# Moving two dt_lo to VectorE, the third sequence's gathers behind u_lo, and completing the first in_proj tile early

## The chip, the cores and the metric

The kernel runs on one Trainium2 chip, on 8 cores that do the same work on different data and exchange nothing. Each core has TensorE (PE), VectorE (DVE), ScalarE (ACT) and GpSimd (POOL), each with an in-order queue of its own, and SyncE (SP), which here only issues DMAs. The metric is the device time of the slowest core, in microseconds; lower is better.

## The reference

For 32 sequences of 512 tokens (4 sequences on a core):

```python
h = table[x] * keep_mask[x]                      # embedding, 256 wide
n = layernorm(h)
u, res = split(n @ in_proj_w.T)                  # 512 and 256 wide
u = causal_conv4(u) + conv_b                     # depthwise, 4 taps
delta = softplus(u @ dt_proj_w.T + dt_proj_b)
g = u * sigmoid(delta)
y = scan(state = 0.9 * state + 0.1 * g)          # along the tokens
h = h + y @ out_proj_w.T + res
out = h + mx_quantized_linear(layernorm(h))      # FP6 blocks of 32
```

## The kernel before

A core works through its four sequences s = 0..3, each 512 tokens by 256, in a hand-written software pipeline. There is no planner: each engine's program is a list of calls in the order of the source, and an engine executes its list strictly in order. Engines meet only at semaphores (`wait_ge` and `then_inc`), so a call that waits holds back all that stands behind it in the same list. The lists stand at L422 to L492 (GpSimd), L629 to L742 (ScalarE), L971 to L1096 (VectorE), L1412 to L1500 (TensorE) and L274 to L304 (SyncE).

A matrix product at full precision is made of three products of rounded halves: hi times hi, lo times hi and hi times lo, where x_hi is x rounded to a shorter format (a ScalarE copy) and x_lo = x - x_hi (a subtraction on GpSimd or VectorE). So each operand of a product has a hi and a lo part with a semaphore for each.

The steps of a sequence, with the engine that does them:

- `gather(s, chunks)` (GpSimd, L325): an indirect DMA for each of the four chunks of 128 tokens. `gathered[s][0]` counts chunks 0 and 1, `gathered[s][1]` chunks 2 and 3; both chunks of a half must have landed before its reader goes on.
- `mask_rows(s, chunks)` (ScalarE, L522): multiplies by the mask. Statistics of the layernorm: `statistics1` on VectorE for the first two sequences (L814), ScalarE sums for the others. Then `moments1` or `mean1`/`variance1` and `inverse_root1` on GpSimd (L348 to L366, a power and small products), and `normalise1` on ScalarE (L538, four chunks).
- `transpose_n1` (TensorE, L1132), `split_nT` on ScalarE (nT_hi, L561) and on VectorE (nT_lo, L842).
- `in_proj(s, m)` (TensorE, L1207 to L1214) into four PSUM tiles m = 0..3. For the first sequence it is cut into two halves of the tokens: `first_in_proj_hi(part, m)` (L1173, L1176: in_hi and in_lo times nT_hi) and `first_in_proj_lo(part, m)` (L1182: in_hi times nT_lo), which signals `u_psum[m]` after the second half.
- `first_tap` (ScalarE, L568), then three taps of `convolve` for each tile m (VectorE, L853), giving u; `split_u` on ScalarE (u_hi, L575) and GpSimd (u_lo, L373).
- `dt_proj` (TensorE, L1229, L1230, L1235): for each k the products with u_hi wait for `u_hi_ready[k]` and, in the first sequence, for dt_lo of that k; the products with u_lo wait for `u_lo_ready[k]`.
- `tanh` (ScalarE, L580), `gate` (VectorE, L862) giving g, `split_g` on ScalarE (g_hi, L586) and GpSimd (g_lo, L379), `out_proj` (TensorE, L1300 to L1304), `scan` (VectorE, L882), `merge` (TensorE, L1320 to L1341), and then the quantised linear layer.

The weights are prepared on the way. `in_proj_lo(k)` is VectorE's subtraction for the first projection (L755), `dt_proj_hi(k)` a ScalarE copy (L503) and `dt_proj_lo(k)` a GpSimd subtraction of 128 by 512 (L337). SyncE loads out_wT, ffn_w and the bias once `gathered[1][1]` is complete (L282). `weight_neighbours` on VectorE (L770 to L787) quantises ffn_w, and stands in VectorE's list between the first sequence's convolution and `split_nT(1)`; `compare_weight` (L792 to L795) stands before `gate(1, 0)`.

The second sequence's part of TensorE's list is in_proj(1), out_proj(0), dt_proj(1, (0, 1), all k), merge(0), transpose_n1(2), the rest of dt_proj(1), in_proj(2). In GpSimd's list u_lo of the second sequence (`split_u(1, m)`) stands behind `split_g(0, 3)`, with `variance1(2)` and `inverse_root1(2)` between m = 1 and m = 2. ScalarE's list around the first sequence's end is:

```python
            out_proj_hi()
            split_nT(1)
            mask_rows(2, range(0, 2))
            tanh(0, 0)
            tanh(0, 1)
            split_g(0, 0)
            first_tap(1, 0)
            tanh(0, 2)
```

Of the kernel before, what the change touches and what calls it, by code (L numbers as in the profile page):

```python
# [28 lines left out]
ALU = mybir.AluOpType  # L29
# [3 lines left out]
P = 128  # L33
# [19 lines left out]
def lm_tower_kernel(nc, x, table, in_wT, small, dt_wT, out_wT, ffn_w, ffn_b, out):  # L53
# [14 lines left out]
    with ExitStack() as ctx:  # L68
# [6 lines left out]
        def sem(name):  # L75
            return ctx.enter_context(nc.semaphore(name))
# [70 lines left out]
        zeroed, ident_ready, const_ready, gate_b_ready = (  # L147
            sem(n) for n in ("zeroed", "ident_ready", "const_ready", "gate_b_ready"))
        in_hi_ready, in_lo_ready = sems("in_hi_ready", KD), sems("in_lo_ready", KD)
        dt_hi_ready, dt_lo_ready = sem("dt_hi_ready"), sem("dt_lo_ready")  # L150
        ow_hi_ready, ow_lo_ready = sem("ow_hi_ready"), sem("ow_lo_ready")

        ffn_step, ffn_turned, ffn_hi_ready, ffn_copied, ffn_lo_ready = (
# [39 lines left out]
        def half_span(half):  # L193
            return slice(half * C // 2, (half + 1) * C // 2)
# [34 lines left out]
        def u_psum_tile(s, m):  # L229

            return psO_tiles[:, m - 2, :] if s < 2 and m >= 2 else psU[:, m % 2, :]
# [75 lines left out]
        def _(pool):  # L307
# [13 lines left out]
            def gather(s, chunks):  # L321
                for c in chunks:
                    at = bass.IndirectOffsetOnAxis(ap=ids[:, s, c:c + 1], axis=0)
                    done = first_gathered[c] if s == 0 else gathered[s][c // (C // 2)]
                    pool.indirect_dma_start(out=rows[:, s, c, :], out_offset=None, in_=table,  # L325
                                            in_offset=at).then_inc(done, 16)
# [6 lines left out]
                pool.tensor_tensor(nmr1[:, cs], nm1[:, cs], rstd1[:, cs], ALU.mult).then_inc(first_nmr, 1)  # L333

            def dt_proj_lo(k):
                pool.wait_ge(dt_hi_ready, k + 1)
                pool.tensor_tensor(dt_lo[:, k, :], dt_stage[:, k, :], f32(dt_hi[:, k, :]),  # L337
                                   ALU.subtract).then_inc(dt_lo_ready, 1)

            def linear_lo():  # L340
                pool.wait_ge(ffn_hi_ready, 1)
# [27 lines left out]
            def split_u(s, m):  # L369
                pool.wait_ge(u_hi_ready[m], s + 1)  # L370
                if m == 0 and s > 0:
                    pool.wait_ge(z_psum[M - 1], s)
                pool.tensor_tensor(u_lo[:, m, :], u[:, m, :], f32(u_hi[:, m, :]), ALU.subtract).then_inc(u_lo_ready[m], 1)  # L373
# [53 lines left out]
            first_inverse_root(1)  # L427
            pool.wait_ge(first_n1, 2)
            gather(1, range(0, C))
            dt_proj_lo(0)  # L430
            dt_proj_lo(1)
            gather(2, range(0, 1))

            split_u(0, 0)
            gather(2, range(1, 2))
            split_u(0, 1)
            dt_proj_lo(2)
            moments1()
            inverse_root1(1)
            split_u(0, 2)  # L440
            dt_proj_lo(3)
            split_u(0, 3)
            gather(2, range(2, C))
            gather(3, range(0, 2))
            split_g(0, 0)
            split_g(0, 1)
            split_g(0, 2)
# [1 line left out]

            split_g(0, 3)  # L450
            split_u(1, 0)
            split_u(1, 1)
            variance1(2)
            inverse_root1(2)
# [40 lines left out]
        def _(act):  # L495
# [19 lines left out]
            def mask_rows(s, chunks=range(C)):  # L515

                for c in chunks:
                    if s == 0:
                        act.wait_ge(first_gathered[c], 16)
                    elif c % (C // 2) == 0:  # L520
                        act.wait_ge(gathered[s][c // (C // 2)], 16 * C // 2)
                    masked = act.activation(h[:, s, c, :], h[:, s, c, :], ACT.Copy, scale=keep[:, s, c],  # L522
                                            accum_out=None if s < 2 else sum1[:, c:c + 1])
                    if c == C - 1:
                        masked.then_inc(h_ready, 1)
                    elif s < 2:
                        masked.then_inc(h_chunk, 1)
# [49 lines left out]
            def tanh(s, m):  # L577
                act.wait_ge(z_psum[m], s + 1)
                z = z_psum_tile(m)
                act.activation(z, z, ACT.Tanh, bias=gate_b[:, m:m + 1], scale=0.5).then_inc(tanh_ready[m], 1)  # L580

            def split_g(s, m):
                act.wait_ge(gated[m], s + 1)
                if m == 0 and s > 0:
                    act.wait_ge(y_psum[1], s)
                act.activation(g_hi[:, m, :], g[:, m, :], ACT.Copy).then_inc(g_hi_ready[m], 1)  # L586
# [68 lines left out]
            split_u(0, 3)  # L655
            out_proj_hi()
            split_nT(1)
            mask_rows(2, range(0, 2))
            tanh(0, 0)
            tanh(0, 1)  # L660
            split_g(0, 0)
            first_tap(1, 0)
            tanh(0, 2)
# [81 lines left out]
        def _(dve):  # L745
# [7 lines left out]
            def in_proj_lo(k):  # L753
                dve.wait_ge(in_hi_ready[k], 1)
                dve.tensor_tensor(in_lo[:, k, :], in_stage[:, k, :], f32(in_hi[:, k, :]),  # L755
                                  ALU.subtract).then_inc(in_lo_ready[k], 1)

            def out_proj_lo():
                dve.wait_ge(ow_hi_ready, 1)
# [69 lines left out]
            def normalise_first(c, parts):  # L829
                dve.wait_ge(first_rstd, parts)  # L830
                dve.tensor_scalar(n1[:, c, :], h[:, 0, c, :], mv1[:, c, 0:1], rstd1[:, c:c + 1], ALU.subtract,
                                  ALU.mult).then_inc(first_n1, 1)

            def first_split_nT(part):
                t = first_tokens(part)
                dve.wait_ge(first_nT_hi, part + 1)
                dve.tensor_tensor(nT_lo[:, 0, :, t], first_psum(part)[:, :, t], f32(nT_hi[:, 0, :, t]),
                                  ALU.subtract).then_inc(first_nT_lo, 1)
# [6 lines left out]
            def convolve(s, *order):  # L845

                taps_done = [0] * M
                done = (tap3_done, tap2_done, tap1_done, u_ready)
                for m in order:
                    taps_done[m] += 1  # L850
                    back = taps_done[m]
                    dve.wait_ge(done[back - 1][m], s + 1)
                    dve.scalar_tensor_tensor(u[:, m, back:T], u_psum_tile(s, m)[:, 0:T - back],  # L853
                                             conv_w[:, m, TAPS - 1 - back:TAPS - back], u[:, m, back:T],
                                             ALU.mult, ALU.add).then_inc(done[back][m], 1)
# [117 lines left out]
            for part in range(2):  # L973
                statistics1(0, first_part(part), first_stats)
                variance1(first_part(part), first_stats, first_aggr, first_var, part + 1)
                if part == 0:
                    dve.wait_ge(small_loaded, 16)
                    dve.tensor_scalar(gate_b[:], dt_b, 0.5, -0.5 * math.log(2.0), ALU.mult,
                                      ALU.add).then_inc(gate_b_ready, 1)
                    normalise_first(0, 1)  # L980
            in_proj_lo(1)
            normalise_first(2, 2)
            first_split_nT(0)
            first_split_nT(1)

            convolve(0, 0, 0, 0)
            convolve(0, 1, 1, 1)
            statistics1(1, half_span(0), None)
            convolve(0, 2, 2, 2)
            statistics1(1, half_span(1), bn1_done)  # L990
            dve.wait_ge(n1_ready, 1)
            variance1(span(None), bn1_done, aggr1_done, None, 1)
# [106 lines left out]
        def _(pe):  # L1099
# [67 lines left out]

            def first_in_proj_hi(part, m):
                t, o = first_tokens(part), slice(m * P, (m + 1) * P)
                tile = u_psum_tile(0, m)  # L1170
                pe.wait_ge(first_nT_hi, part + 1)
                for k in range(KD):
                    pe.matmul(tile[:, t], in_hi[:, k, o], nT_hi[:, 0, k, t], start=(part == 0 and k == 0), stop=False)  # L1173
                for k in range(KD):
                    pe.wait_ge(in_lo_ready[k], 1)
                    pe.matmul(tile[:, t], in_lo[:, k, o], nT_hi[:, 0, k, t], start=False, stop=False)  # L1176

            def first_in_proj_lo(part, m):
                t, o = first_tokens(part), slice(m * P, (m + 1) * P)
# [42 lines left out]

            def dt_hi_products(s, m, k):
                o = slice(m * P, (m + 1) * P)
                if s == 0:
                    pe.wait_ge(dt_lo_ready, k + 1)
                if m == 0:
                    pe.wait_ge(u_hi_ready[k], s + 1)
                pe.matmul(z_psum_tile(m), dt_hi[:, k, o], u_hi[:, k, :], start=(k == 0), stop=False)  # L1229
                pe.matmul(z_psum_tile(m), dt_lo[:, k, o], u_hi[:, k, :], start=False, stop=False)  # L1230
# [183 lines left out]
            keep_clock(psZ[:, 0, 0:P], WARM_UP)  # L1414
            first_to_channels(0)
            keep_clock(psZ[:, 0, 0:P], 2)
            first_in_proj_hi(0, 0)
            first_in_proj_hi(0, 1)
            first_to_channels(1)
            first_in_proj_hi(0, 2)  # L1420
            first_in_proj_hi(0, 3)
            for m in range(M):
                first_in_proj_lo(0, m)
                first_in_proj_hi(1, m)
                first_in_proj_lo(1, m)
            pe.wait_ge(first_nT_lo, 2)
            dt_proj(0, range(M), (0,))
# [117 lines left out]
```

## Time and profile before

| | |
|---|---|
| median of 3 runs | 154.51 us (154.46 to 155.98) |
| the profiled execution | 154.63 us |
| its span on the slowest core (core 4) | 152.8 us; the cores lie between 151.9 and 152.8 |
| around the span | 1.8 us |
| busy in the span | PE 89%, DVE 77%, POOL 59%, ACT 55% |
| granted TensorE clock | 1.0 (2.4 GHz) in all 40 slices |

The span runs from the first to the last instruction of a core. All times in the sections below count from its start. A timeline row gives start, duration, engine, line, operation, output and inputs, and how many instructions are merged; the brackets hold the idle time ahead of it on its engine and what ended it. In a row that merges several instructions, they overlap by some 0.1 us.

### The profile page before, as it was taken

To read this page: it belongs to the slowest core of one execution; us is meant where nothing else is said; L and a number is where in the kernel's file an instruction comes from. 1 tells how busy PE (TensorE), PEld (TensorE's weight loads), DVE (VectorE), ACT (ScalarE), POOL (GpSimd) and SP (SyncE) were. 2 spreads that over 40 slices of the span, in tenths; PEclk is the share of its full clock that TensorE was granted. 3 is DMA by queue.
4 is the path that set the end of the run, shared out by engine and by line. 5 is a ranking of instruction groups with operands and counts; after the bars stand their busy time and mean duration, and the time that the engine had idled before them with its cause. 6 is when DMAs were issued, how large, how long until landed. Compare 5 with 4: busy or idle time off the path is not lost.

```text
span 152.8 us, 2225 instructions; the slowest of 8 cores (151.9 to 152.8 us)
## 1 busy us (share of the span) xinstructions
PE 135.9 (89%) x792; PEld 116.7 (76%) x792; DVE 117.9 (77%) x202; ACT 83.9 (55%) x162; POOL 90.7 (59%) x104
## 2 busy tenths in 40 slices
PE   0097967988999999999999899999999989999892
PEld 0095965865878899888789688887999989999571
DVE  0156399999799988999999744899999255997932
ACT  3254778198899773489853259353332495005530
POOL 5754799997999951939984603649346085040260
PEclk9999999999999999999999999999999999999999
DMA  5758226601300020000000000000300000030016
GB/s 42 239 123 218 64 76 176 126 14 48 89 2 2 0 73 0 0 0 0 0 4 0 0 0 0 0 4 0 137 0 0 4 0 2 4 137 0 2 55 219
DMA packets 5035, 7.12 MB, mean 47 GB/s; under 512 B 800, under 2 KB 3744, under 8 KB 5024
## 3 DMA queue, kind: packets, MB, share of 16 engines
q1 hardware_dynamic: 4112, 4.86, 11.3%
q0 software_dynamic: 768, 2.11, 5.7%
q8 instruction: 6, 0.10, 0.3%
q14 instruction: 5, 0.04, 0.1%
q10 hardware_dynamic: 144, 0.01, 0.1%
HBM read 4.88 MB, written 2.10 MB: 46 GB/s over the span
## 4 chain that ended last, share of the span: by engine, by line
PE 58%; DVE 17%; DMA 11%; POOL 6%; issue 4%; ACT 3%; SPq 0%; DVEq 0%
DMA rows<-table,ids 5%; DMA h<-ffn_w 5%; DVE u L853 4%; POOL rows L325 4%; PE psT L1301 2%; PE psT L1300 2%; PE psT L1304 2%; PE psU L1207 2%; PE psZ L1404 2%; PE psU L1214 2%; PE psU L1208 2%; PE psO L1404 2%; PE psO L1320 2%; PE psO L1321 2%; PE psO L1322 2%
## 5 line engine op out<-in xcount | busy, mean ns | idle before, releaser
L853 DVE SCALAR_TENSOR_TENSOR u<-psU,smalls,u 128x511 f32<-128x511 f32 (+2 forms) x36 | 25.8, 744 | 2.5 <-ACT u L568 1.9
L373 POOL TENSOR_TENSOR u_lo<-u,u_hi 128x512 fp32r<-128x512 f32 x16 | 21.7, 1363 | 7.4 <-ACT u_hi L575 7.2
L379 POOL TENSOR_TENSOR g_lo<-g,g_hi 128x512 fp32r<-128x512 f32 x12 | 15.8, 1334 | 12.4 <-ACT g_hi L586 12.3
L325 POOL DMA_INDIRECT rows<-table,ids x16 | 17.3, 1081 | 5.4 <-issue 3.7
L575 ACT ACTIVATE u_hi<-u 128x512 fp32r<-128x512 f32 x16 | 10.0, 629 | 12.5 <-DVE u L853 12.2
L568 ACT ACTIVATE u<-psU,smalls 128x512 f32<-128x512 f32 x12 | 9.2, 776 | 6.9 <-PE psU L1214 6.5
L1104 PE MATMUL psZ<-ident 128*128 128x128 f32 x20 | 4.4, 398 | 8.0 <-DMA rows<-table,ids 8.0
L1229 PE MATMUL psZ<-u_hi,dt_hi 128*128 128x512 f32 x24 | 9.8, 406 | 1.2 <-ACT u_hi L575 1.2
L1104 PEld LDWEIGHTS psZ<-ident 128*128 128x128 f32 x20 | 4.0, 303 | 7.9 <-issue 7.9
L538 ACT ACTIVATE n<-rows,nmr,rstd 128x256 f32<-128x256 f32 x14 | 7.4, 590 | 4.6 <-POOL nmr L366 3.5
L1229 PE MATMUL psT<-u_hi,dt_hi 128*128 128x512 f32 x24 | 9.7, 403 | 0.0
L1235 PE MATMUL psZ<-u_lo,dt_hi 128*128 128x512 f32 x24 | 8.1, 404 | 1.7 <-POOL u_lo L373 1.7
L1300 PE MATMUL psT<-g_hi,ow_hi 128*128 128x512 f32 x24 | 9.6, 400 | 0.0
L1320 PE MATMUL psO<-in_hi,nT_hi 128*128 128x256 f32 x32 | 9.5, 298 | 0.0
L1301 PE MATMUL psT<-g_hi,ow_lo 128*128 128x512 f32 x24 | 9.5, 396 | 0.0
L1230 PE MATMUL psT<-u_hi,dt_lo 128*128 128x512 f32 x24 | 9.5, 396 | 0.0
L1304 PE MATMUL psT<-g_lo,ow_hi 128*128 128x512 f32 x24 | 9.5, 396 | 0.0
L1230 PE MATMUL psZ<-u_hi,dt_lo 128*128 128x512 f32 x24 | 9.5, 396 | 0.0
L522 ACT ACTIVATE rows<-rows 128x256 f32<-128x256 f32 x16 | 7.8, 502 | 2.8 <-DMA rows<-table,ids 2.8
L403 POOL TENSOR_TENSOR rstd<-ve,neg_half 128x2 f32<-128x2 f32 x2 | 2.3, 1150 | 11.4 <-DVE ve L923 11.4
L1321 PE MATMUL psO<-in_lo,nT_hi 128*128 128x256 f32 x32 | 9.0, 282 | 0.0
L1322 PE MATMUL psO<-in_hi,nT_lo 128*128 128x256 f32 x32 | 9.0, 281 | 0.0
(204 smaller groups left out, 448.6 us busy)
## 6 DMA issues: line engine op xcount, KB each, us to landing
dt_stage<-dt_wT SPq DMA_DIRECT2D x4, 256.0 KB, 3.5
out<-h SPq DMA_DIRECT2D x2, 512.0 KB, 3.2
g<-in_wT SPq DMA_DIRECT2D x2, 384.0 KB, 5.4
ow_stage<-out_wT SPq DMA_DIRECT2D x1, 512.0 KB, 6.5
out<-h SPq DMA_DIRECT2D x2, 256.0 KB, 2.4
rows<-table,ids POOLq DMA_INDIRECT x16, 3.2
h<-ffn_w SPq DMA_DIRECT2D x1, 256.0 KB, 7.3
out<-dt_stage SPq DMA_DIRECT2D x1, 256.0 KB, 2.7
```

What stands on the lines that cost most here:

```text
L325: pool.indirect_dma_start(out=rows[:, s, c, :], out_offset=None, in_=table, in_offset=at).then_inc(done, 16)
L373: pool.tensor_tensor(u_lo[:, m, :], u[:, m, :], f32(u_hi[:, m, :]), ALU.subtract).then_inc(u_lo_ready[m], 1)
L379: pool.tensor_tensor(g_lo[:, m, :], g[:, m, :], f32(g_hi[:, m, :]), ALU.subtract).then_inc(g_lo_ready[m], 1)
L853: dve.scalar_tensor_tensor(u[:, m, back:T], u_psum_tile(s, m)[:, 0:T - back], conv_w[:, m, TAPS - 1 - back:TAPS - back], u[:, m, back:T], ...
L1229: pe.matmul(z_psum_tile(m), dt_hi[:, k, o], u_hi[:, k, :], start=(k == 0), stop=False)
L1230: pe.matmul(z_psum_tile(m), dt_lo[:, k, o], u_hi[:, k, :], start=False, stop=False)
L1300: pe.matmul(psT[:, d, :], ow_hi[:, k, o], g_hi[:, k, :], start=(k == 0), stop=False)
L1301: pe.matmul(psT[:, d, :], ow_lo[:, k, o], g_hi[:, k, :], start=False, stop=False)
L1304: ins = pe.matmul(psT[:, d, :], ow_hi[:, k, o], g_lo[:, k, :], start=False, stop=(k == M - 1))
L1320: pe.matmul(psO[:, c, :], nT_hi[:, s % 2, k, t], in_hi[:, k, RES], start=(start and k == 0), stop=False)
L1321: pe.matmul(psO[:, c, :], nT_hi[:, s % 2, k, t], in_lo[:, k, RES], start=False, stop=False)
L1322: ins = pe.matmul(psO[:, c, :], nT_lo[:, s % 2, k, t], in_hi[:, k, RES], start=False, stop=(stop and k == KD - 1))
```

## The change

Two of the four dt_lo (k = 0, 1) go from GpSimd to VectorE, into the place ahead of the first convolution, with a semaphore for each engine. In GpSimd's list the four gathers of the third sequence (s = 2) stand together behind u_lo of the first sequence, and the first two gathers of the fourth sequence (s = 3) behind `split_u(1, 0)`; `split_u(0, 2)` stands ahead of `moments1`. ScalarE masks the first half of the third sequence behind `tanh(0, 1)`. On VectorE `normalise_first(2, 2)` goes ahead of `in_proj_lo(1)`, and the third tile's convolution ahead of the second sequence's first statistics. On TensorE the products of the first in_proj are reordered: those of in_hi and nT_hi of the first half for all four tiles come first, the ones with in_lo later, and tiles 2 and 3 get theirs inside the loop of tiles 0 and 1.

```diff
@@ GpSimd's list
             gather(1, range(0, C))
-            dt_proj_lo(0)
-            dt_proj_lo(1)
-            gather(2, range(0, 1))
 
             split_u(0, 0)
-            gather(2, range(1, 2))
+            dt_proj_lo(2)
             split_u(0, 1)
-            dt_proj_lo(2)
+            split_u(0, 2)
             moments1()
             inverse_root1(1)
-            split_u(0, 2)
             dt_proj_lo(3)
             split_u(0, 3)
-            gather(2, range(2, C))
-            gather(3, range(0, 2))
+            gather(2, range(0, C))
             split_g(0, 0)
             split_g(0, 1)
             split_g(0, 2)
...
             split_g(0, 3)
             split_u(1, 0)
+            gather(3, range(0, 2))
             split_u(1, 1)
             variance1(2)
             inverse_root1(2)
@@ ScalarE's list
             split_nT(1)
-            mask_rows(2, range(0, 2))
             tanh(0, 0)
             tanh(0, 1)
+            mask_rows(2, range(0, 2))
             split_g(0, 0)
@@ VectorE
+            def dt_proj_lo(k):
+                dve.wait_ge(dt_hi_ready, k + 1)
+                dve.tensor_tensor(dt_lo[:, k, :], dt_stage[:, k, :], f32(dt_hi[:, k, :]),
+                                  ALU.subtract).then_inc(dt_lo_by_dve, 1)
...
+            normalise_first(2, 2)
             in_proj_lo(1)
-            normalise_first(2, 2)
             first_split_nT(0)
             first_split_nT(1)
+            dt_proj_lo(0)
+            dt_proj_lo(1)
 
             convolve(0, 0, 0, 0)
             convolve(0, 1, 1, 1)
+            convolve(0, 2, 2, 2)
             statistics1(1, half_span(0), None)
-            convolve(0, 2, 2, 2)
             statistics1(1, half_span(1), bn1_done)
@@ TensorE
             def dt_hi_products(s, m, k):
                 o = slice(m * P, (m + 1) * P)
-                if s == 0:
-                    pe.wait_ge(dt_lo_ready, k + 1)
+                if s == 0 and k < 2:
+                    pe.wait_ge(dt_lo_by_dve, k + 1)
+                elif s == 0:
+                    pe.wait_ge(dt_lo_by_pool, k - 1)
...
-            first_in_proj_hi(0, 0)
-            first_in_proj_hi(0, 1)
+            for m in range(M):
+                first_in_proj_hi(0, m)
             first_to_channels(1)
-            first_in_proj_hi(0, 2)
-            first_in_proj_hi(0, 3)
+            first_in_proj_lo_weight(0, 0)
+            first_in_proj_lo_weight(0, 1)
             for m in range(M):
                 first_in_proj_lo(0, m)
                 first_in_proj_hi(1, m)
+                first_in_proj_lo_weight(1, m)
+                if m < 2:
+                    first_in_proj_lo_weight(0, m + 2)
                 first_in_proj_lo(1, m)
```

In the changed kernel `first_in_proj_hi(part, m)` holds only the two products of in_hi and nT_hi, and `first_in_proj_lo_weight(part, m)` the two of in_lo and nT_hi, with the wait for in_lo.

## Rows read from the trace of the kernel before

**Rows 1.** The page: the chain that ended last, shares by engine.

```profile
PE 58%; DVE 17%; DMA 11%; POOL 6%; issue 4%; ACT 3%; SPq 0%; DVEq 0%
```

**Rows 2.** The chain in order of time (start, length, what), 13 to 70 us.

```profile
22.69 7.29 DMA h<-ffn_w
...
36.29 1.14 DVE nT_lo L842
...
37.57 0.47 PE psU L1207
...
66.36 0.66 ACT u L568
```

**Rows 3.** Windows: stretch, length; busy PE, PEld, DVE, ACT, POOL; clock, DMA share, GB/s.

```profile
40.60:53.20 12.60, 12.60 (x56) 10.12 (x55) 12.38 (x17) 11.49 (x27) 11.86 (x13) 1.00 0.04 12
```

**Rows 4.** TensorE's timeline: the second sequence's products with u_lo, k = 1, 2, 3.

```profile
51.23 0.63 PE L1235 MATMUL psZ<-u_lo,dt_hi 128*128 128x512 f32 x2
...
52.63 0.63 PE L1235 MATMUL psZ<-u_lo,dt_hi 128*128 128x512 f32 x2
...
54.04 0.62 PE L1235 MATMUL psZ<-u_lo,dt_hi 128*128 128x512 f32 x2
```

**Rows 5.** GpSimd's timeline, 10 to 55 us.

```profile
10.41 0.73 POOL L331 TENSOR_TENSOR rstd<-ve,neg_half 128x2 f32<-128x2 f32 x1 [1.56 <-DVE ve L827]
...
13.55 1.34 POOL L331 TENSOR_TENSOR rstd<-ve,neg_half 128x2 f32<-128x2 f32 x1 [2.13 <-DVE ve L827]
...
20.42 2.52 POOL L337 TENSOR_TENSOR dt_lo<-dt_stage,dt_hi 128x512 fp32r<-128x512 f32 x2
...
33.42 1.47 POOL L373 TENSOR_TENSOR u_lo<-u,u_hi 128x512 fp32r<-128x512 f32 x1 [0.23 <-ACT u_hi L575]
...
36.37 0.94 POOL L325 DMA_INDIRECT rows<-table,ids  x1 [0.30 <-issue]
...
40.59 3.81 POOL L379 TENSOR_TENSOR g_lo<-g,g_hi 128x512 fp32r<-128x512 f32 x3
...
46.23 2.56 POOL L373 TENSOR_TENSOR u_lo<-u,u_hi 128x512 fp32r<-128x512 f32 x2
49.06 0.20 POOL L353 TENSOR_TENSOR ve<-square,eps 128x4 f32<-128x4 f32 x1 [0.27 <-ACT n L533]
...
50.62 2.55 POOL L373 TENSOR_TENSOR u_lo<-u,u_hi 128x512 fp32r<-128x512 f32 x2
53.34 1.29 POOL L325 DMA_INDIRECT rows<-table,ids  x1 [0.17 <-issue]
```

**Rows 6.** VectorE's timeline, 19 to 55 us.

```profile
19.15 4.54 DVE L853 SCALAR_TENSOR_TENSOR u<-psU,smalls,u 128x511 f32<-128x511 f32 x6 [1.50 <-ACT u L568]
...
30.72 1.24 DVE L773 TENSOR_SCALAR bscale<-amax 128x16 f32<-128x16 f32 x1
...
52.70 1.02 DVE L792 TENSOR_TENSOR linear_copy<-xd,h 128x512 f32<-128x512 f32 x1
53.64 0.68 DVE L793 TENSOR_TENSOR xT<-xd,h 128x512 f32<-128x512 f32 x1
```

**Rows 7.** ScalarE's timeline, 30 to 45 us.

```profile
30.74 2.08 ACT L538 ACTIVATE n<-rows,nmr,rstd 128x256 f32<-128x256 f32 x4 [3.51 <-POOL nmr L366]
...
36.20 1.24 ACT L580 ACTIVATE psZ<-psZ,gate_b 128x512 f32<-128x512 f32 x2
...
39.25 0.78 ACT L568 ACTIVATE u<-psU,smalls 128x512 f32<-128x512 f32 x1 [0.56 <-PE psU L1214]
39.93 0.65 ACT L580 ACTIVATE psT<-psT,gate_b 128x512 f32<-128x512 f32 x1
...
44.28 0.62 ACT L586 ACTIVATE g_hi<-g 128x512 fp32r<-128x512 f32 x1
```

**Rows 8.** The mask's line: count, duration in ns (minimum, median, maximum), forms.

```profile
L522 ACT ACTIVATE rows<-rows x16: 493/501/511, 7.8 to 63.2; 128x256 f32<-128x256 f32 x16
```

**Rows 9.** The gather's line: from issue to landing, all sixteen.

```profile
DMA to landing us min/median/max: 2.8/3.2/7.5
```

More of the change, by code:

```diff
@@ L149, in lm_tower_kernel @@
         in_hi_ready, in_lo_ready = sems("in_hi_ready", KD), sems("in_lo_ready", KD)
-        dt_hi_ready, dt_lo_ready = sem("dt_hi_ready"), sem("dt_lo_ready")
+        dt_hi_ready, dt_lo_by_dve, dt_lo_by_pool = (sem(n) for n in ("dt_hi_ready", "dt_lo_by_dve", "dt_lo_by_pool"))
         ow_hi_ready, ow_lo_ready = sem("ow_hi_ready"), sem("ow_lo_ready")
@@ L337, in dt_proj_lo @@
                 pool.tensor_tensor(dt_lo[:, k, :], dt_stage[:, k, :], f32(dt_hi[:, k, :]),
-                                   ALU.subtract).then_inc(dt_lo_ready, 1)
+                                   ALU.subtract).then_inc(dt_lo_by_pool, 1)
             def linear_lo():
@@ L1169, in first_in_proj_hi, with first_in_proj_lo_weight @@
                 t, o = first_tokens(part), slice(m * P, (m + 1) * P)
-                tile = u_psum_tile(0, m)
                 pe.wait_ge(first_nT_hi, part + 1)
                 for k in range(KD):
-                    pe.matmul(tile[:, t], in_hi[:, k, o], nT_hi[:, 0, k, t], start=(part == 0 and k == 0), stop=False)
+                    pe.matmul(u_psum_tile(0, m)[:, t], in_hi[:, k, o], nT_hi[:, 0, k, t], start=(part == 0 and k == 0),
+                              stop=False)
+            def first_in_proj_lo_weight(part, m):
+                t, o = first_tokens(part), slice(m * P, (m + 1) * P)
                 for k in range(KD):
                     pe.wait_ge(in_lo_ready[k], 1)
-                    pe.matmul(tile[:, t], in_lo[:, k, o], nT_hi[:, 0, k, t], start=False, stop=False)
+                    pe.matmul(u_psum_tile(0, m)[:, t], in_lo[:, k, o], nT_hi[:, 0, k, t], start=False, stop=False)
             def first_in_proj_lo(part, m):
```

## The prediction

> **What bounds the kernel now.** Start with the chain that ended last. Its shares [rows 1] say that TensorE carries most of the time, but a share is a mean over stages, so read the same chain in order of time [rows 2]. Up to 37.57 us it runs through the load of ffn_w, VectorE's weight work and nT_lo. From 37.57 to 66.36 us every piece of it is a TensorE product, without a wait, and there ScalarE's tap of the third sequence takes over. So two things are to be asked of the change. How much sooner does TensorE begin in_proj(1)? And does it still find its operands ready until 66.36? What is lost or won at its end reaches the end of the kernel, since the chain behind is not edited.
>
> Next take the windows over 40.6 to 53.2 us [rows 3]: TensorE is busy 12.60 of 12.60 us, GpSimd 11.86. GpSimd is nearly full exactly where it makes u_lo of the second sequence. TensorE's products with that u_lo start at 51.23 (k = 1), 52.63 (k = 2) and 54.04 (k = 3) [rows 4]. GpSimd finished these u_lo at 48.79, halfway of 50.62 to 53.17, so 51.90, and 53.17 [rows 5]. The slack is 2.4, 0.7 and 0.9 us. That is the narrow place; anything over 0.9 us put into GpSimd's list ahead of it is felt.
>
> **The front end.** normalise_first goes ahead of in_proj_lo(1), which leaves VectorE idle while GpSimd takes the power: it took 1.34 us the second time, beside in_proj_lo(1), and 0.73 the first time, beside little [rows 5]. So n1 may come 0.61 sooner, at most; in_proj_lo(1) now runs behind it, and TensorE has eight products ahead of its transposes as before. The bounds for the first convolution are 0 and 0.61 sooner; I take 0.2, near the lower end, as both of those stand in the way. It then starts at 18.95.
>
> Two dt_lo on VectorE: the same operation at the same size with both inputs in SBUF took 0.68 [rows 6], so up to 1.36 us. VectorE was idle 1.50 us ahead of its first convolution [rows 6], 1.3 with the 0.2 taken off, and overlapping neighbours fit into that. I cost them at nothing; without that cover they cost 1.3. GpSimd loses 2.52 us of work [rows 5], but not of time: its next call waits for u_hi(0), which comes after three taps. VectorE's reordered calls do the same work. Three tiles of three taps at 4.54 / 2 = 2.27 us [rows 6] end at 18.95 + 6.8 = 25.76; u_hi(2) takes 0.62 (the same copy in [rows 7]), and is there at 26.4. Ahead of it GpSimd has u_lo(0), dt_lo(2) and u_lo(1), 1.28 each, each behind its own ScalarE copy, until about 26.5; that covers the moved dt_lo(2). u_lo(2) ends at 27.75. The statistics are done by then. Moments to nmr are 1.56 (49.06 to 50.62, [rows 5]) and one small product of 0.2, so n1 starts on ScalarE at 29.45 against 30.74 [rows 7]. It takes 2.08, u_hi(3) follows to 32.1, and u_lo(3) ends at 33.4, or up to 33.9 if it waits for VectorE's casts; before it took 1.47 and ended at 34.89 [rows 5].
>
> ScalarE went from n1 (30.74) to the first tanh (36.20) without a wait, 5.46 us [rows 7]; two masks of 0.5 [rows 8] leave that stretch, so nT_hi is done at 29.45 + 5.46 - 1.0 = 33.9. VectorE then needs 1.14 for nT_lo and TensorE 0.14 more [rows 2]. That gives 35.2 as the earliest start of in_proj(1). VectorE's weight work lies between: its operation of 128 by 16 elements took 1.24 us beside GpSimd's u_lo [rows 6], and how much of such waiting goes is open. If all stays, the start is as before, 37.57. I take 35.6, near the lower end, as GpSimd idles in part of that stretch. **The front end gains 2.0 us (0 to 2.4).**
>
> SyncE's queue passes nothing: its wait for gathered[1][1] and the loads behind it stand as before, with no gather of s = 2 beside them. The load landed just as VectorE came to it (22.69 + 7.29 = 29.98, [rows 2]), and VectorE comes 0.3 earlier; if the load doesn't, that 0.3 is lost, which the next part hides.
>
> **What takes the gain back on ScalarE.** The gathers of s = 2 begin 0.17 behind u_lo(3), at 33.6 to 34.1. One holds GpSimd 0.94 and the next comes 0.30 later [rows 5], so the second starts at 34.8 to 35.3. The shortest time from issue to landing is 2.8 [rows 9]: 37.6 to 38.1, and I take 37.9. ScalarE's mask of that half now stands behind tanh(0, 1), which is done early: TensorE has the last u_lo at 33.4 to 33.9, needs 0.5 more, and two tanh take 1.24 [rows 7], so ScalarE stands at 35.65 and waits 2.2 us in its in-order queue. Behind it are g_hi(0), the tap of in_proj(1) and the next tanh, so VectorE's gates and convolutions too. Masks until 38.9, a copy and a tap of 0.55 and 0.7: the third tanh starts at 40.15, against 39.93 before [rows 7]. The gain is gone on ScalarE and VectorE. From that tanh to g_hi(3) the list is unchanged (39.93 to 44.28 and 0.62, [rows 7]), so g_hi(3) is ready at 45.1.
>
> **What adds time on GpSimd.** g_lo(3) from 45.15 to 46.4 (1.28), u_lo(0) of the second sequence to 47.7. Then come the two gathers of s = 3, two at 0.94 with 0.17 and 0.30 ahead: 2.35 us, to 50.05. Before, gathers stood ahead of 40.59, and what they delayed there (g_lo) was not yet needed. Queued behind them: u_lo(1) to 51.35 (48.79 before), variance and root 1.56, u_lo(2) to 54.2 (51.9), u_lo(3) to 55.5 (53.17). For these TensorE waits; it takes k = 2 at 54.3, then 0.47 for it and 0.94 for the hi products of k = 3, and k = 3 starts at 55.7 against 54.04 [rows 4]: +1.7 us. The masks that read the gathers of s = 3 come later still and hide their landing.
>
> A second cost is contention. VectorE's compare_weight has three operations with two inputs in SBUF, the first at 52.70, and it lengthened to 1.02 beside u_lo [rows 6]; the gather behind that took 1.29 instead of 0.94 [rows 5]. In the changed order they meet u_lo(2) and u_lo(3). Bounds: nothing, if GpSimd is always first, and 3 x 0.68 = 2.0. I take 0.5, near what the nearest row (0.35 on a gather) shows. By the Trainium skill (SBUF — State Buffer, Who interferes with whom), a VectorE instruction with two SBUF inputs and a GpSimd instruction that reads SBUF exclude each other, and the one that starts first holds the shared ports for its whole length. By that rule each of the three could hold u_lo in turn and the sum would be +3.7. The trace agrees for the first (1.02), but the second ran at 0.68 while the gather was in progress.
>
> **Sum.** +1.7 + 0.5 = +2.2 us at the end of dt_proj(1), and from there the chain as before. The front end's 2.0 is not in the sum: it turns into waiting of TensorE for g_lo and u_lo. The profiled execution took 154.63 (span 152.8, 1.8 around it), 0.1 over the median of 154.51. 154.51 + 2.2 = **156.7 us**.
>
> **Rivals.** *GpSimd is on time, and nothing changes.* If the gathers land by about 36, ScalarE doesn't wait, and GpSimd works without a gap from 38.7 (33.9, 0.17, four gathers): 3.81 for three g_lo, 0.4 for two small products of 0.20 [rows 5], 1.28 + 1.28 to 45.5, gathers to 47.8, then 1.28, 1.56 and 2.55: u_lo(3) at 53.2, as before. The time is 154.5. It decides at the landing, which would have to be 1.9 us sooner than worked out; for it speaks that GpSimd's spans are rough, against it the shortest landing of sixteen [rows 9]. Chance 0.25.
>
> *Faster.* If a gather left GpSimd free for the next call, the 2.35 would fall away, and with an early landing the front end's 2.0 would carry through: 152.6. Against it: an issue gap of 0.30 stands even between gathers [rows 5], and GpSimd does not go on before. Chance 0.07.
>
> *Worse.* The compare operations hold u_lo the full 2.0: 154.5 + 3.7 = 158.2. Or the two dt_lo aren't covered and all that follows them is 1.3 later: 158.0. For it speaks the 1.24 of [rows 6], against it the 0.68. Chance 0.15.
>
> **How the numbers follow.** The forecast has 0.53, with its own range from 155.9 (no contention, landing a little sooner) to 157.5. A measurement of this kernel can tell about 1%, 1.5 us, from no change. Slower by more: most of the forecast (0.47) and the worse case, 0.62. Within: 0.25 and the rest of the forecast, 0.31. Faster: 0.07. The range 154.2 to 158.1 takes in the first rival and nearly all of the worse one.
>
> **What would show it.** Right: in_proj(1) starts near 35.6; ScalarE idles about 2 us ahead of the first mask of s = 2, released by the gather's DMA; the third tanh stands near 40; TensorE waits for u_lo of the second sequence, about 1.5 us in all, and ends dt_proj(1, (0, 1)) about 2 us later than before; VectorE's idle time ahead of the first convolution is nearly filled. Wrong: no wait of ScalarE for the gather, or u_lo(3) of the second sequence by 53.2, or a tap of s = 2 before 66.36.

## The result and the profile after

The changed kernel takes 157.12 us in the median of five executions, four of which lie from 156.77 to 158.05, against 154.51: the ratio is 1.015, with a 95% interval of 1.011 to 1.019. It is slower by 1.5%, 2.6 us in the medians; the forecast was 156.7. Left out of ratios and of the table below are executions in which cores of a die ran at a lower granted clock (here the fifth, 169.89 us, at 0.83) and those over 1.5% above the fastest of their version (two of C, one each of E and J). The profiled execution took 157.04 us, its span on the slowest core (core 4 again) 155.2 against 152.8.

The chain that ended last, shares by engine:

```profile
PE 51%; POOL 14%; ACT 11%; DVE 11%; DMA 6%; issue 5%; POOLq 0%; DVEq 0%; ACTq 0%
```

In [rows 1] it was TensorE 58% and GpSimd 6%. The same chain in order of time, start, length, what:

```profile
34.68 2.55 DMA rows<-table,ids
...
52.45 1.73 POOL u_lo L374
...
68.34 0.66 ACT u L565
```

Between 37.57 and 66.36 the chain was TensorE alone [rows 2]. Now a gather, ScalarE and GpSimd stand in it up to u_lo at 52.45, and the tap of the third sequence starts at 68.34 instead of 66.36, 1.98 later. The window of [rows 3] (stretch, length; busy PE, PEld, DVE, ACT, POOL; clock, DMA share, GB/s):

```profile
40.60:53.20 12.60, 10.76 (x43) 7.41 (x42) 12.39 (x18) 9.91 (x25) 10.79 (x13) 1.00 0.08 22
```

TensorE was busy for all of the 12.60 us and is now idle for 1.84 of them. What it waits for stands in its own timeline:

```profile
35.42 0.47 PE L1214 MATMUL psU<-nT_hi,in_hi 128*128 128x512 f32 x1 [0.65 <-DVE nT_lo L844]
...
50.95 0.73 PE L1244 MATMUL psZ<-u_lo,dt_hi 128*128 128x512 f32 x2 [0.96 <-POOL u_lo L374]
54.23 0.73 PE L1244 MATMUL psZ<-u_lo,dt_hi 128*128 128x512 f32 x2 [1.61 <-POOL u_lo L374]
55.93 0.73 PE L1244 MATMUL psZ<-u_lo,dt_hi 128*128 128x512 f32 x2
```

in_proj(1) begins 2.15 us earlier than in [rows 2] (1.84 in the median of the eight cores), yet the products with u_lo of k = 2 and k = 3 begin 1.60 and 1.89 later than in [rows 4]. So 4 us are lost between. ScalarE's timeline has the first part of it:

```profile
34.11 1.24 ACT L577 ACTIVATE psZ<-psZ,gate_b 128x512 f32<-128x512 f32 x2 [0.66 <-PE psZ L1244]
37.44 0.51 ACT L519 ACTIVATE rows<-rows 128x256 f32<-128x256 f32 x1 [2.08 <-DMA rows<-table,ids]
...
39.62 0.64 ACT L577 ACTIVATE psT<-psT,gate_b 128x512 f32<-128x512 f32 x1
...
43.97 0.63 ACT L583 ACTIVATE g_hi<-g 128x512 fp32r<-128x512 f32 x1
```

The first tanh comes 2.09 earlier than in [rows 7], then ScalarE idles for 2.08 ahead of the mask, and the third tanh is only 0.31 earlier. GpSimd's timeline shows how that reaches g_lo, and the second part:

```profile
13.34 0.70 POOL L331 TENSOR_TENSOR rstd<-ve,neg_half 128x2 f32<-128x2 f32 x1 [2.15 <-DVE ve L829]
...
31.66 1.53 POOL L374 TENSOR_TENSOR u_lo<-u,u_hi 128x512 fp32r<-128x512 f32 x1 [1.46 <-ACT u_hi L572]
33.35 1.02 POOL L325 DMA_INDIRECT rows<-table,ids  x1 [0.16 <-issue]
34.68 0.95 POOL L325 DMA_INDIRECT rows<-table,ids  x1 [0.31 <-issue]
...
37.18 1.25 POOL L325 DMA_INDIRECT rows<-table,ids  x1 [0.30 <-issue]
39.14 1.29 POOL L380 TENSOR_TENSOR g_lo<-g,g_hi 128x512 fp32r<-128x512 f32 x1 [0.71 <-ACT g_hi L583]
...
44.68 1.30 POOL L380 TENSOR_TENSOR g_lo<-g,g_hi 128x512 fp32r<-128x512 f32 x1 [0.69 <-ACT g_hi L583]
45.93 1.31 POOL L374 TENSOR_TENSOR u_lo<-u,u_hi 128x512 fp32r<-128x512 f32 x1
47.38 0.96 POOL L325 DMA_INDIRECT rows<-table,ids  x1
48.65 0.95 POOL L325 DMA_INDIRECT rows<-table,ids  x1 [0.30 <-issue]
49.61 1.28 POOL L374 TENSOR_TENSOR u_lo<-u,u_hi 128x512 fp32r<-128x512 f32 x1
...
52.40 3.48 POOL L374 TENSOR_TENSOR u_lo<-u,u_hi 128x512 fp32r<-128x512 f32 x2
```

GpSimd is done with its gathers of s = 2 at 38.43 and then waits for ScalarE's g_hi. The two gathers at 47.38 and 48.65 lie between two u_lo for which TensorE waits; they hold the second one up by 2.37 us (47.24 to 49.61). And the last two u_lo take 3.48 where they took 2.55 [rows 5]. VectorE's timeline shows with whom they met, and how the front end went:

```profile
16.85 1.28 DVE L757 TENSOR_TENSOR dt_lo<-dt_stage,dt_hi 128x512 fp32r<-128x512 f32 x2
18.43 4.54 DVE L855 SCALAR_TENSOR_TENSOR u<-psU,smalls,u 128x511 f32<-128x511 f32 x6 [0.30 <-issue]
...
29.66 0.69 DVE L772 TENSOR_REDUCE amax<-h 128x16 f32<-128x512 f32 x1 [0.47 <-DMA h<-ffn_w]
...
52.38 0.67 DVE L794 TENSOR_TENSOR linear_copy<-xd,h 128x512 f32<-128x512 f32 x1
52.97 1.76 DVE L795 TENSOR_TENSOR xT<-xd,h 128x512 f32<-128x512 f32 x1
54.65 1.78 DVE L797 SCALAR_TENSOR_TENSOR linear_copy<-xd,linear_copy 128x512 f32<-128x512 f32 x1
```

The two dt_lo fill 1.28 of VectorE's idle 1.50 [rows 6], and the convolution still begins 0.72 earlier; 0.21 of that was there before the second power on GpSimd began (13.34 against 13.55 in [rows 5]). The second and third operation of compare_weight take 1.1 us longer than the first.

### The profile page after: what moved, and what is told of

It reads as the page before. It is cut to its first block, busy times and chain, and to the rows that moved or that the text cites. A ratio compares the mean times of both kernels' runs of the same rounds, so it can differ in the third digit from the quotient of the medians.

```text
span 155.2 us, 2225 instructions; the slowest of 8 cores (154.2 to 155.2 us)
## 1 busy us (share of the span) xinstructions
PE 136.6 (88%) x792; PEld 116.2 (75%) x792; DVE 119.1 (77%) x204; ACT 83.9 (54%) x162; POOL 88.7 (57%) x102
## 4 chain that ended last, share of the span: by engine, by line
PE 51%; POOL 14%; ACT 11%; DVE 11%; DMA 6%; issue 5%; POOLq 0%; DVEq 0%; ACTq 0%
POOL u_lo L374 5%; DMA rows<-table,ids 5%; DVE u L855 4%; POOL rows L325 4%; ACT u L565 3%; PE psZ L1413 2%; ACT rows L519 2%; PE psO L1413 2%; PE psO L1329 2%; PE psO L1331 2%; PE psO L1330 2%; PE psT L1239 2%; PE psT L1238 2%; PE psT L1244 2%; ACT n L535 2%
## 5 line engine op out<-in xcount | busy, mean ns | idle before, releaser
L374 POOL TENSOR_TENSOR u_lo<-u,u_hi 128x512 fp32r<-128x512 f32 x16 | 22.7, 1426 | 9.9 <-ACT u_hi L572 9.5
```

## The experiments

The time is that of the slowest of 8 cores, and in some kernels one core comes late for a reason of its own (last section). So the table has three measures: the ratio of the times to the kernel before with its 95% interval; the median of the spans of all cores, beside that of the kernel before on the same chip (of the changed kernel: on another chip); and how many cores lay over 1.2 us above the median of their row. The versions ran on several chips, between which the median core of the kernel before differs by 0.2.

| version | ratio | median core, us | before | late cores |
|---|---|---|---|---|
| changed kernel | 1.015 [1.011, 1.019] | 154.8 | 152.1 to 152.3 | 1 of 32 |
| A gathers of s = 3 back | 1.008 [1.004, 1.011] | 152.4 | 152.1 | 13 of 64 |
| B mask later | 1.010 [1.005, 1.015] | 153.4 | 152.1 | 7 of 48 |
| C both, A and B | 1.001 [0.995, 1.006] | 151.9 | 152.2 | 3 of 32 |
| D compare_weight later | 1.013 [1.010, 1.017] | 153.95 | 152.3 | 3 of 32 |
| E two dt_lo alone | 1.000 [0.997, 1.003] | 151.5 | 152.3 | 7 of 72 |
| F first in_proj alone | 0.999 [0.996, 1.002] | 151.9 | 152.2 | 3 of 72 |
| G gathers in idle slots | 0.991 [0.988, 0.995] | 150.1 | 152.1 | 15 of 80 |
| H G, earlier warm-up | 0.996 [0.992, 0.999] | 150.9 | 152.2 | 5 of 64 |
| I G, four fillers | 0.986 [0.980, 0.992] | 150.8 | 152.2 | 0 of 24 |
| J G, two fillers | 0.989 [0.986, 0.992] | 150.4 | 152.3 | 3 of 72 |

A time or a span can't tell where a version gains. So the profiled executions are also counted from TensorE's first product of in_proj(1) to its products with u_lo of k = 0 and of k = 3 of the second sequence. These are medians of eight cores, in us; the cores lie within 0.2 of each other, in the changed kernel and in D within 1.1:

| version | to k = 0 | to k = 3 |
|---|---|---|
| kernel before, and G | 12.25 | 16.47 |
| changed kernel | 13.35 | 20.86 |
| A | 14.12 | 18.34 |
| B | 12.26 | 19.61 |
| C | 14.12 | 18.34 |
| D | 13.34 | 20.14 |

in_proj(1) itself starts at 36.68 in the kernel before and at 34.84 in the changed one. So 1.84 is won ahead of it and 4.39 lost behind it: 1.10 up to k = 0, and 3.29 from there to k = 3.

**A. The gathers of s = 3 back ahead of split_g(0, 0)**, the rest as changed:

```diff
             gather(2, range(0, C))
+            gather(3, range(0, 2))
             split_g(0, 0)
...
             split_u(1, 0)
-            gather(3, range(0, 2))
             split_u(1, 1)
```

> The changed kernel with one edit undone: the first two gathers of the fourth sequence (s = 3) stand ahead of split_g(0, 0) again, so GpSimd has no gather between u_lo(0) and u_lo(1) of the second sequence. GpSimd theory (the loss comes from u_lo of the second sequence being late behind those gathers): that u_lo(1) ends near 49.0 instead of 50.9, u_lo(3) near 53.1 instead of 55.9, TensorE's product with u_lo(3) starts near 53.5, and the time falls from 157.1 to about 154.4. Mask theory (the loss is ScalarE's 2.1 us wait for the gathers of the third sequence): that wait stays, and so does the time, 156.5 to 157.2. Front theory (dt_lo on VectorE and the reordered first in_proj cost time): 157.

It gives back 2.4 of the 2.7 us on the median core, and 2.52 of the 4.39 behind in_proj(1). GpSimd's timeline on the slowest core (core 6):

```profile
40.86 0.94 POOL L325 DMA_INDIRECT rows<-table,ids  x1 [0.30 <-issue]
41.82 3.79 POOL L380 TENSOR_TENSOR g_lo<-g,g_hi 128x512 fp32r<-128x512 f32 x3
...
47.15 2.57 POOL L374 TENSOR_TENSOR u_lo<-u,u_hi 128x512 fp32r<-128x512 f32 x2
...
51.52 2.56 POOL L374 TENSOR_TENSOR u_lo<-u,u_hi 128x512 fp32r<-128x512 f32 x2
```

u_lo(0) and u_lo(1) follow each other again, and the last two take 2.56, as they are all but done when compare_weight comes. So A takes away the contention together with the gathers. But six gathers now stand ahead of the first g_lo, which starts 5.51 us behind in_proj(1) in the median (3.02 before, 4.07 in the changed kernel). All that A still loses, 1.87, lies ahead of k = 0: the front end's gain is used up there. In the time of the slowest core only 1.0 us came back, as 13 of 64 cores were late.

**B. The mask of the first half beside that of the second**, which takes away ScalarE's wait:

```diff
             tanh(0, 1)
-            mask_rows(2, range(0, 2))
...
-            mask_rows(2, range(2, C))
+            mask_rows(2, range(0, C))
```

> The changed kernel, with the first half of the third sequence's mask moved on ScalarE beside its second half, so that ScalarE has no wait for those gathers behind tanh(0, 1); GpSimd's list is as in the changed kernel. GpSimd theory: ScalarE's third tanh starts near 37.6 instead of 39.6, but u_lo(3) of the second sequence still ends near 54, since 2.3 us of gathers stand ahead of it: about 155.5. Mask theory: the 2.1 us wait was the loss, so 155 or less, and with the front end's gain down to 153. Front theory: 157.

1.4 us on the median core, 1.25 of it behind in_proj(1): the wait was a cost of its own. The first g_lo starts 3.05 us behind in_proj(1), as before (3.02), and k = 0 comes at 12.26. So up to there nothing is lost any more, though the four gathers of s = 2 stand ahead of g_lo as in the changed kernel. What B still loses, 3.14, arises from k = 0 to k = 3, where the gathers of s = 3 stand and where u_lo(2) and u_lo(3) take 3.41.

**C. Both edits**, those of A and B:

```diff
             gather(2, range(0, C))
+            gather(3, range(0, 2))
...
-            mask_rows(2, range(0, 2))
...
+            mask_rows(2, range(0, C))
```

> Both edits of the first two experiments on the changed kernel: the fourth sequence's gathers ahead of split_g(0, 0), and the first half of the third sequence's mask beside its second half. GpSimd theory: its list is the bound (six gathers in a row end near 41, then it works without a gap as in the first experiment), so the missing wait of ScalarE gives nothing more: u_lo(3) of the second sequence and the cores' spans as in the first experiment, 152.4 for the median core. Mask theory: the two gains add, 2.4 and 1.4, and the median core comes to 151 or less.

2.9 us on the median core, not the 3.8 that A and B add up to, and 0.3 under the kernel before. Behind in_proj(1) the mask gives nothing on top of A (18.34 in both): the first g_lo starts 5.51 us behind in_proj(1) in both, behind six gathers. So the two are not terms of a sum: ScalarE's wait costs where GpSimd would be ready for g_lo sooner, as with the four gathers of the changed kernel, and nothing where GpSimd comes later anyway. The 0.5 between the median cores of A and C isn't shown to be the mask's. The row of C rests on four executions; two more, of 157.07 and 157.35 us, have 7 late cores of 16, so its time is less sure.

**D. compare_weight behind the gates of the second sequence:**

```diff
-            compare_weight()
             gate(1, 0)
             gate(1, 1)
+            compare_weight()
```

> The changed kernel with compare_weight behind gate(1, 1) on VectorE instead of ahead of gate(1, 0), so that its three operations with two SBUF inputs no longer stand beside GpSimd's u_lo(2) and u_lo(3) of the second sequence. If contention was a term of the loss: u_lo(2) and u_lo(3) take 2.55 us together instead of 3.48, TensorE's product with u_lo of k = 3 starts at 55.0 to 55.3 instead of 55.93, and the time is 156.3 (0.6 to 0.9 less than the changed kernel). Rival: the lengthening only fell into time in which TensorE or VectorE would have waited for something else (VectorE's gates come first now, and GpSimd's g_lo(1, 0) with them): the two u_lo shorten, but the time stays at 157.0 or more. Second rival: another pair of operations meets the same ports (the gates then run beside u_lo) and u_lo stays at 3.2 us or more.

GpSimd's timeline on core 2:

```profile
54.04 2.52 POOL L374 TENSOR_TENSOR u_lo<-u,u_hi 128x512 fp32r<-128x512 f32 x2
```

VectorE's timeline there:

```profile
59.21 0.68 DVE L794 TENSOR_TENSOR linear_copy<-xd,h 128x512 f32<-128x512 f32 x1
59.81 0.69 DVE L795 TENSOR_TENSOR xT<-xd,h 128x512 f32<-128x512 f32 x1
60.41 0.69 DVE L797 SCALAR_TENSOR_TENSOR linear_copy<-xd,linear_copy 128x512 f32<-128x512 f32 x1
```

Apart, both sides have their own length again: 2.52 for 3.48, and 0.68 to 0.69 for 1.76 and 1.78. The median core gains 0.85 us (on another chip), and k = 3 comes 0.72 sooner behind in_proj(1), so contention was a term of the loss. The gates need the products of k = 3, so it isn't their new place that gave this. The slowest core's time stays at 157.17: on core 2 the first convolution began at 19.96, on five others by 18.31.

**E. The two dt_lo on VectorE alone**, in the kernel before, tried twice:

```diff
-            dt_proj_lo(0)
-            dt_proj_lo(1)
             gather(2, range(0, 1))
... VectorE
             first_split_nT(1)
+            dt_proj_lo(0)
+            dt_proj_lo(1)
```

> The kernel before with one part of the change alone: dt_lo(0) and dt_lo(1) on VectorE, ahead of the first convolution; all gathers, masks and the first in_proj as before. GpSimd theory: 2.5 us leave GpSimd's list, VectorE has the two subtractions in its 1.5 us idle time, the moments come sooner, and the time falls by 0.5 to 1.5, to about 153.5. Front theory: the subtractions push the first convolution back by up to 1.3: 155.0 to 155.8.

One single execution of it counts, 155.01 us, and decides nothing. Again, in more rounds:

> The kernel before with only the first two dt_lo moved to VectorE ahead of the first convolution, a second time, as the first gave no verdict. If the work is covered and GpSimd's list becomes shorter: 153.5 to 154.2, ratio 0.994 to 0.998, the median core 0.8 to 1.2 us under that of before, and the product with u_lo of k = 3 at 52.0. Rival, the move costs what it saves: 154.5 and the median core as before.

The median core gains 0.8 us, the slowest nothing (7 of 72 cores late).

**F. The first in_proj's order alone**, in the kernel before, with n1 ahead of in_proj_lo(1):

```diff
+            normalise_first(2, 2)
             in_proj_lo(1)
-            normalise_first(2, 2)
... TensorE
-            first_in_proj_hi(0, 0)
-            first_in_proj_hi(0, 1)
+            for m in range(M):
+                first_in_proj_hi(0, m)
             first_to_channels(1)
-            first_in_proj_hi(0, 2)
-            first_in_proj_hi(0, 3)
+            first_in_proj_lo_weight(0, 0)
+            first_in_proj_lo_weight(0, 1)
...
```

> The kernel before with one part of the change alone: the order of the first in_proj on TensorE, and n1 ahead of in_proj_lo(1) on VectorE. The term in the prediction: the power on GpSimd takes 0.7 instead of 1.34, the first convolution starts 0.2 to 0.6 earlier, and as GpSimd's list is full behind it, the median core gains 0 to 0.5 on 152.1. If the reorder costs time (front theory), the convolution starts later.

0.3 us on the median core, nothing that the time shows. Neither part of the front end costs anything.

**G. The gathers in GpSimd's idle slots.** The changed kernel's GpSimd is idle for 1.28 us ahead of u_lo(0) and for 1.46 ahead of u_lo(3) of the first sequence. One gather of s = 2 goes into each, the others behind u_lo(3), those of s = 3 with them:

```diff
             gather(1, range(0, C))
+            gather(2, range(0, 1))
...
             dt_proj_lo(3)
+            gather(2, range(1, 2))
             split_u(0, 3)
-            gather(2, range(0, C))
+            gather(2, range(2, C))
+            gather(3, range(0, 2))
...
-            gather(3, range(0, 2))
             split_u(1, 1)
```

> The changed kernel with the gathers placed where GpSimd was idle in its profile: gather 0 of the third sequence right behind gather(1) (1.3 us idle there), gather 1 behind dt_lo(3) (1.5 us idle), gathers 2 and 3 as in the changed kernel, and the first two of the fourth sequence ahead of split_g(0, 0). GpSimd theory: ScalarE finds the gathers landed (no 2.1 us wait), u_lo(3) of the second sequence ends near 51.5, and the front end's 2 us carry through: 152.5, faster than both kernels. Mask theory: about 154.5 to 155, as only the wait goes. Front theory: 157, since the front end is unchanged. If the load of ffn_w lands later beside the early gather (29.7 in the changed kernel), up to 0.5 is lost.

GpSimd's timeline on core 0:

```profile
20.04 0.95 POOL L325 DMA_INDIRECT rows<-table,ids  x1 [0.30 <-issue]
21.03 1.29 POOL L374 TENSOR_TENSOR u_lo<-u,u_hi 128x512 fp32r<-128x512 f32 x1
...
29.86 1.02 POOL L325 DMA_INDIRECT rows<-table,ids  x1 [0.16 <-issue]
31.19 1.51 POOL L374 TENSOR_TENSOR u_lo<-u,u_hi 128x512 fp32r<-128x512 f32 x1 [0.30 <-ACT u_hi L574]
...
37.61 3.81 POOL L380 TENSOR_TENSOR g_lo<-g,g_hi 128x512 fp32r<-128x512 f32 x3
...
47.65 2.55 POOL L374 TENSOR_TENSOR u_lo<-u,u_hi 128x512 fp32r<-128x512 f32 x2
```

The window from 40 to 60 us on that core:

```profile
40.00:60.00 20.00, 20.00 (x107) 16.92 (x107) 18.92 (x31) 14.28 (x34) 14.06 (x19) 1.00 0.06 14
```

Both gathers are covered: u_lo(0) starts at the end of the first within 0.04 us, u_lo(3) still waits 0.30 for its u_hi. TensorE is busy throughout. in_proj(1) starts at 34.91 in the median and k = 3 comes 16.47 behind it, as before. The median core gains 2.0 on the kernel before, 4.7 on the changed one: this is the front end's gain, kept. The time is 0.9% under that of the kernel before, and the interval leaves out 1.

**H. G with twelve dummy products ahead of TensorE's first wait:**

```diff
+            keep_clock(psZ[:, 0, 0:P], 12)
             pe.wait_ge(first_gathered[0], 16)
             keep_clock(psZ[:, 0, 0:P], WARM_UP)
```

> The third experiment's kernel (gathers in GpSimd's idle time) with 12 more dummy products ahead of TensorE's wait for the first gather. In that experiment most cores took 150.1 and two 152.0; those two waited 1.6 us on TensorE for a late chunk and ran the first in_proj at a granted clock of 0.60 and 0.55 between 14 and 18 us, and the first convolution started at 20.2 instead of 18.1. If the warming-up before that matters, all cores run the first in_proj at full clock and the time falls from 153.6 to about 152. If only the idle time right ahead of the first in_proj matters, nothing changes.

0.8 us worse than G on the median core, with a mean clock of 0.99 or less on 37 of 64 cores (G: 7 of 80). In the profiled execution TensorE of core 5 waited 2.32 us behind the dummy products, and its granted clock was 0.78 from 12 to 14 us and 0.50 from 14 to 16; on core 0 it waited 1.24 and kept 1.00. So these products ahead of a wait helped nothing.

**I and J. G with dummy products behind the transposes of the first chunk**, four, then two:

```diff
                         ins = pe.transpose(...)
+                    if part == 0 and c == 0:
+                        keep_clock(psZ[:, 0, 0:P], 4)
```

> The third experiment's kernel with 4 dummy products between the first and the second chunk's transposes on TensorE, in the gap in which it waits for the second chunk (0.3 to 1.6 us). If the gap is what lowers the clock on some cores, all cores run the first in_proj at full clock and the time falls from 153.6 to about 152, at up to 0.4 us more on cores whose gap is short. If not, 153.6 to 154.

> The gathers of s = 2 in GpSimd's idle slots, and two dummy products instead of four behind the transposes of the first chunk. If TensorE's long wait for the second chunk is what lowers the granted clock on some cores, and two products break it as four did: no core 1.2 us over the median, the median core at 150.3 to 150.6 (four fillers 150.8, none 150.1), the time 152.3 to 153.0. Rival, two are too few: about one core in five is at 152.0 again and the time is 153.6.

Four make the ordinary core 0.7 slower than in G and leave no late core among 24; two cost 0.3 and leave 3 of 72, and 2 of 8 in one more execution of 155.12 us. Core 7, the slowest of J's profiled execution at 151.5, came behind for another gap: TensorE idled for 1.4 of the 2 us from 20 us on (last section). The intervals of G, I and J overlap; that I is the best of them isn't shown.

## Why the prediction came out as it did

The forecast was +2.2 us, the result +2.6 in the medians and +2.41 between the two profiled executions. By its steps:

- **dt_lo at nothing, hidden by VectorE's idle time.** Held: E costs nothing. Ahead of it n1 came sooner by more than the 0.2 taken: the power took 0.70 for 1.34 [rows 5], and the convolution began at 18.43, not 18.95 (in the median of the cores 0.49 sooner than before).
- **The front end gains 2.0.** in_proj(1) began at 35.42 (forecast 35.6), though VectorE came to ffn_w 0.47 before it had landed. In the median of the cores it came 1.84 sooner. G shows that this is real and worth 2.0 on the median core at the end of the kernel if nothing takes it back. In the profiled executions of E and F in_proj(1) starts 0.48 and 0.41 sooner than before; what the other edits add wasn't tried alone.
- **ScalarE waits 2.2 us for the gather of s = 2.** 2.08 measured. The gather landed at 37.23 instead of 37.9, the one size missed here, and the third tanh came at 39.62 instead of 40.15. B shows that the wait costs, 1.25, and that in the changed kernel it is the wait and not the four gathers ahead of g_lo that holds g_lo up. With six gathers there, in A and C, it is the gathers.
- **Gathers of s = 3 ahead of u_lo(1): 2.35.** 2.37 measured; u_lo(1) ended at 50.89 (forecast 51.35). A gives back 2.52, but not for the gathers alone. Of the 3.29 lost from k = 0 to k = 3, 0.71 goes in D; the 2.58 that stays is the gathers' by difference.
- **Contention 0.5.** Mis-sized: 0.93, and D gives back 0.72 at k = 3. It had been weighed by a gather that met one such operation (+0.35, [rows 5, 6]); here two operations met two u_lo. By the Trainium skill (SBUF — State Buffer, Who interferes with whom) such operations exclude each other; the trace agrees in the main: two u_lo (2.55) and three operations (2.05) make 4.6 us one after the other, and they lie from 52.38 to 56.43, 4.05. GpSimd paid 0.93 of that, not the 2.0 that the forecast had as upper bound.
- **Sum at dt_proj(1).** k = 3 was to start 2.2 late and started 1.89 late. By the prediction's own rows u_lo(3) is ready at 55.5 + 0.5 = 56.0, which is 2.0 late; the 2.2 counts 0.2 twice. Then u_lo(1) ended 0.46 sooner than worked out and contention was 0.43 larger: two misses of opposite sign, so that the total came so close is in part luck. TensorE waited 2.57 us for u_lo (0.96 and 1.61), not the 1.5 given as a sign. The tap of s = 2 is 1.98 late and the span 2.4 longer. Core 4 takes 86.44 us behind the tap before and 86.86 after; the medians of the eight cores are 86.68 and 86.76, and the cores of one execution differ by 0.6, so this 0.4 isn't the change's.

The rival "GpSimd is on time" needed a landing by about 36 us; it came at 37.23. "Faster" fell, as every gather held GpSimd some 0.95 us or more. "Worse" had its mechanism, at 0.93 of its 2.0.

## What to carry to other kernels

Ask of every moved DMA issue which work of its own engine now stands behind it, and who waits for that work: two gathers of 0.95 us are harmless in an idle slot and cost 2.4 us between two operands of a busy TensorE. Gains and waits in different engines don't add up: behind in_proj(1) A gave 2.5 and B 1.25, and both together 2.5. A shorter front end is worth something only when the scarce engine behind it isn't filled at the same time.

## What was not expected of the hardware

Some cores run TensorE slower in the first in_proj, and the slowest core sets the time. Windows of G, core 3 (columns as above; the clock is the third number from the end):

```profile
12.00:14.00 2.00, 0.69 (x6) 0.69 (x6) 0.92 (x5) 1.22 (x3) 0.14 (x1) 1.00 0.37 102
14.00:16.00 2.00, 1.76 (x9) 1.57 (x8) 1.41 (x3) 0.98 (x2) 1.46 (x3) 0.60 0.54 194
16.00:18.00 2.00, 2.00 (x12) 2.00 (x11) 0.47 (x1) 0.60 (x2) 1.72 (x2) 0.55 0.20 51
```

and core 0 of the same execution:

```profile
14.00:16.00 2.00, 2.00 (x17) 1.81 (x16) 1.74 (x4) 1.36 (x3) 1.48 (x1) 1.00 0.21 82
16.00:18.00 2.00, 2.00 (x19) 2.00 (x18) 1.70 (x4) 1.56 (x3) 1.58 (x2) 1.00 0.34 90
```

Core 3 has a granted clock of 0.60 and 0.55, mostly 1.2 GHz, and does 9 and 12 products where core 0 does 17 and 19. Ahead of that its TensorE had waited for the second chunk, in its timeline:

```profile
13.31 0.44 PE L1121 MATMUL psT<-ident,n 128*128 128x128 f32 x2 [1.61 <-ACT n L537]
```

On core 0 that wait was 0.99. The two late cores of this execution, 3 and 7, have a span of 152.0, the other six 149.7 to 150.3. In A, B and D late cores are in part of this kind: core 2 of D has a granted clock of 0.59 and 0.55 in the same two stretches, core 4 of B 0.53 and 0.61, and core 6 of A does 10 products from 14 to 16 us, there at a granted clock of 1.00 in the record. So these versions gained more on the median core than in the time.

With dummy products in the gap the profiled executions show none of it. From TensorE's first product of the first in_proj to the first convolution all eight cores take 4.5 us in I and in J; in G six take 4.5 and cores 3 and 7 take 5.8, and in H six of eight take 5.5 to 6.2. That is one execution of each (I's isn't among the 24 cores of its row).

A second kind of late core stays, in which the first convolution is on time: core 1 of I, core 7 of J and core 7 of B, the slowest there. On them ScalarE stood 1.88 to 3.12 us ahead of a tap of the first sequence, for a cause that the trace doesn't name, and in_proj(1) starts 18.1 to 20.0 us behind the first convolution, on most cores about 16.65.

Why the second chunk comes later on some cores stays open, and how long a wait it takes: core 2 of D waited 1.22 us and fell, core 0 of H waited 1.24 and kept 1.00.
